# Attention and FFN block on one core: token setup and head 0 merged into one period with own orders for three engines

## What was changed

`prepare` and the period of head 0 become one period, whose orders on TensorE, ScalarE and VectorE are three new lists. Batch 1's A, B and C of head 0 and the score tiles 0 and 1 get new places; the last two context turns become groups (`Y`) of their own in the ring of banks, and the keys of both batches now stand ahead of the first score tile. GpSimd rotates batch 1's context and splits the value weights earlier, and rotates the three query chunks of batch 1, VectorE those of batch 0 (before, VectorE had chunks 0 and 1 of batch 0 and chunk 0 of batch 1, GpSimd the others). The number of operations of each kind stays the same.

```diff
...
-PREPARE = (("A", 0), ("B", 0, 0), ("B", 0, 1), ("B", 0, 2), ("K", 0, 0), ("K", 0, 1), ("A", 1), ("C", 0),
-           ("B", 1, 0), ("B", 1, 1), ("B", 1, 2))
+OPEN_PE = (
+    ("turn", "x", 2), ("turn", "x", 1), ("turn", "x", 3), ("turn", "x", 0), ("A", 0), ("turn", "k", 1),
+    ("turn", "x", 7), ("turn", "x", 5), ("turn", "x", 4), ("turn", "k", 0), ("turn", "x", 6), ("B", 0, 0),
+    ("B", 0, 1), ("B", 0, 2), ("A", 1), ("Y", 3), part(0, 3, ("C", 0)), part(1, 3, ("C", 0)), ("Y", 2),
+    part(2, 3, ("C", 0)), ("B", 1, 0), ("B", 1, 1), ("B", 1, 2), ("K", 0, 0), ("K", 1, 0), A0, ("K", 0, 1),
+    ("K", 1, 1), part(0, 3, ("C", 1)), part(1, 3, ("C", 1)), ("score", 0), ("score", 1), part(2, 3, ("C", 1)),
+    ("B", 0, 0, "next"), ("B", 0, 1, "next"), ("B", 0, 2, "next"), A1, ("T", 0, 0), ("score", 2), ("T", 0, 1),
+    ("score", 3), ("T", 1, 0), ("T", 1, 1), ("T", 2, 0), ("score", 4), ("T", 2, 1), ("T", 3, 0), ("T", 3, 1),
+    part(0, 3, C0), part(1, 3, C0), part(2, 3, C0), ("B", 1, 0, "next"), ("M",), ("B", 1, 1, "next"),
+    ("B", 1, 2, "next"), ("score", 5), ("score", 6), part(0, 8, V0), part(1, 8, V0), part(2, 8, V0), part(3, 8, V0),
+    part(4, 8, V0), part(5, 8, V0), part(6, 8, V0), part(7, 8, V0), ("T", 4, 0), ("T", 4, 1), ("T", 5, 0),
+    ("score", 7), part(0, 3, C1), ("O", 0, 0), ("T", 5, 1), ("T", 6, 0), part(1, 3, C1), part(2, 3, C1), ("O", 0, 1),
+    ("O", 0, 2), ("T", 6, 1), ("O", 0, 3),
+)
+OPEN_ACT = (
+    ("start root", 0), ("turn", "x", 2), ("turn", "x", 1), ("turn", "x", 3), ("turn", "x", 0), ("start root", 1),
+    ("values", 0), ("A", 0), ("turn", "k", 1), ("turn", "x", 7), ("turn", "x", 5), ("turn", "x", 4), ("turn", "k", 0),
+    ("turn", "x", 6), ("abs", 2), ("A", 1), ("values", 1), ("Y", 3), ("Y", 2), ("C", 0), ("K", 0, 0),
+    ("K", 1, 0), ("double", 0), A0, ("K", 0, 1), ("K", 1, 1), ("abs", 0), ("C", 1), ("exp", 0), ("double", 1), ("exp", 1), A1,
+    ("T", 0, 0), ("T", 0, 1), ("exp", 2), ("T", 1, 0), ("T", 1, 1), ("T", 2, 0), ("exp", 3), ("T", 2, 1), ("T", 3, 0),
+    ("T", 3, 1), C0, ("exp", 4), ("M",), ("exp", 5), ("abs", 1), V0, ("T", 4, 0), ("T", 4, 1), ("T", 5, 0),
+    ("exp", 6), ("T", 5, 1), ("T", 6, 0), C1, ("double", 0, "next"), ("T", 6, 1), ("exp", 7),
+)
+OPEN_DVE = (
+    ("count", 1), ("count", 0), ("count", 3), ("count", 2), ("variance", 0), ("inverse", 0), ("normed", 2),
+    ("normed", 1), ("normed", 3), ("count", 4), ("normed", 0), ("turn", "x", 2), ("turn", "x", 1), ("count", 6),
+    ("turn", "x", 3), ("turn", "x", 0), ("count", 7), ("count", 5), ("variance", 1), ("inverse", 1), ("normed", 5),
+    ("normed", 6), ("normed", 4), ("normed", 7), ("A", 0), ("turn", "k", 1), ("turn", "x", 7), ("turn", "x", 5),
+    ("turn", "x", 4), ("turn", "k", 0), ("B", 0, 0), ("B", 0, 1), ("turn", "x", 6), ("rotate", 0, 0),
+    ("rotate", 0, 1), ("A", 1), ("B", 0, 2), ("rotate", 0, 2), ("Y", 3), ("Y", 2), ("B", 1, 0), ("B", 1, 1), ("C", 0),
+    ("B", 1, 2), ("K", 1, 0), ("K", 0, 0), A0, ("K", 0, 1), ("K", 1, 1), ("max", 0), ("max", 1), ("C", 1),
+    ("B", 0, 0, "next"), ("B", 0, 1, "next"), ("B", 0, 2, "next"), A1, ("max", 2), ("T", 0, 0), ("T", 0, 1),
+    ("max", 3), ("T", 1, 0), ("T", 1, 1), ("T", 2, 0), ("max", 4), ("T", 2, 1), ("T", 3, 0), ("T", 3, 1),
+    ("B", 1, 0, "next"), ("B", 1, 1, "next"), C0, ("M",), ("max", 5), ("B", 1, 2, "next"), ("max", 6), V0,
+    ("T", 4, 0), ("T", 4, 1), ("T", 5, 0), ("O", 0, 0), ("T", 5, 1), ("T", 6, 0), ("O", 0, 1), C1, ("max", 7),
+    ("T", 6, 1), ("O", 0, 2), ("O", 0, 3),
+)
 
...
+        if self.first:
+            self.pe, self.act, self.dve = OPEN_PE, OPEN_ACT, OPEN_DVE
+        elif self.last:
...
-    def turned_high(self, act, n):
-        act.wait_ge(self.turned_full, n + 1)
-        self.nc.scalar.copy(self.target(n, "hi"), self.tile(n)).then_inc(self.turned_hi, 1)
-
-    def normalize(self, dve, b):
-
+    def turned_high(self, act, turn):
+        act.wait_ge(self.turned_full, TURNS.index(turn) + 1)
+        self.nc.scalar.copy(self.target(turn, "hi"), self.tile(turn)).then_inc(self.turned_hi, 1)
+
+    def link(self, dve, ins):
+
+        self.links += 1
+        ins.then_inc(self.chain, 1)
+        dve.wait_ge(self.chain, self.links)
+
+    def count(self, dve, u):
+        dve.wait_ge(self.x_loaded[u // 2], 16)
+        self.nc.vector.bn_stats(self.stats[:, u, :], self.t["acc"][:, u, :]).then_inc(self.stats_seen, 1)
+
+    def variance(self, dve, b):
         nc, half = self.nc, self.half(b)
-
-        def link(ins):
-
-            self.links += 1
-            ins.then_inc(self.chain, 1)
-            dve.wait_ge(self.chain, self.links)
-
+        dve.wait_ge(self.stats_seen, 1 + max(COUNTED.index(u) for u in range(b * U, (b + 1) * U)))
         for u in range(b * U, (b + 1) * U):
-            if u % 2 == 0:
-                dve.wait_ge(self.x_loaded[u // 2], 16)
-            nc.vector.bn_stats(self.stats[:, u, :], self.t["acc"][:, u, :]).then_inc(self.stats_seen, 1)
-        for u in range(b * U, (b + 1) * U):
-            dve.wait_ge(self.stats_seen, u + 1)
             ins = nc.vector.bn_aggr(self.mv[:, u, :], self.stats[:, u, :])
-        link(ins)
+        self.link(dve, ins)
         nc.vector.tensor_scalar(self.var_eps[:, half], self.mv[:, half, 1], EPS, None, ALU.add).then_inc(self.var_ready, 1)
-        inverse_deviation(nc, dve, self.var_eps[:, half], self.root[:, half], self.rstd[:, half], self.tmp[:, half],
-                          self.root_ready, b + 1, link)
-        for u in range(b * U, (b + 1) * U):
-            nc.vector.tensor_scalar(self.normed[:, u, :], self.t["acc"][:, u, :], self.mv[:, u, 0:1], self.rstd[:, u:u + 1],
-                                    ALU.subtract, ALU.mult).then_inc(self.normed_ready, 1)
-
-    def turned_low(self, dve, n):
-        dve.wait_ge(self.turned_hi, n + 1)
-        self.nc.vector.tensor_tensor(self.target(n, "lo"), self.tile(n), self.target(n, "hi").bitcast(F32),
+
+    def inverse(self, dve, b):
+        half = self.half(b)
+        inverse_deviation(self.nc, dve, self.var_eps[:, half], self.root[:, half], self.rstd[:, half], self.tmp[:, half],
+                          self.root_ready, b + 1, lambda ins: self.link(dve, ins))
+
+    def normed_row(self, dve, u):
+        self.nc.vector.tensor_scalar(self.normed[:, u, :], self.t["acc"][:, u, :], self.mv[:, u, 0:1], self.rstd[:, u:u + 1],
+                                     ALU.subtract, ALU.mult).then_inc(self.normed_ready, 1)
...
+    def four_turned(self, kind, k, out):
         for c in range(4):
             src = self.normed[:, k, c * P:(c + 1) * P] if kind == "x" else self.kv_cos[:, 4 * k + c, :]
-            mm = self.nc.tensor.transpose(self.turned[:, n % 4, c * P:(c + 1) * P], src, self.t["ident"][:])
-        mm.then_inc(self.turned_full, 1)
+            mm = self.nc.tensor.transpose(out[:, c * P:(c + 1) * P], src, self.t["ident"][:])
+        return mm
...
-            prepare(Period(Head(0), "prepare"))
+            prepare(Period(Head(0), "first"))
             period(Period(Head(0), "first"))
...
-                for lot in (WQ, WC, WRK):
+                load_lot(p.head.plus(1), WQ)
+                load_chunk(p.head, 0)
+                for lot in (WC, WRK):
                     load_lot(p.head.plus(1), lot)
 
             def period(p):
                 odd = p.head.number % 2
-                load_chunk(p.head, 0 if odd or p.first else 2)
+                if not p.first:
+                    load_chunk(p.head, 0 if odd else 2)
                 if odd:
                     load_key_pair(p.head.plus(1))
...
-                def rotate_here(b, c, rot_free):
-                    pool.wait_ge(group_read, p.emptied_at(("B", b, max(c, 1))))
-                    pool.wait_ge(rot_ready, CQ * b + c)
-                    rotate(p.head, b, c, rot_free)
+                def rotate_here(c):
+                    pool.wait_ge(group_read, p.emptied_at(("B", 1, max(c, 1))))
+                    pool.wait_ge(rot_ready, CQ + c)
+                    rotate(p.head, 1, c, p.full(("C", 0)))
 
                 start.identity(pool)
                 nc.gpsimd.memset(t["magic"][:], MAGIC)
@@ -849,18 +877,17 @@
                 start.rotate_context(pool, 0)
                 first_split(WC, start.first_loaded[WC])
                 first_split(WRK, start.first_loaded[WRK])
+                first_split(WVO, loaded)
+                start.rotate_context(pool, 1)
                 splits[PAIR](p.head)
-                rotate_here(0, 2, None)
                 start.values_low(pool, 0)
-                start.rotate_context(pool, 1)
-                first_split(WVO, loaded)
                 start.values_low(pool, 1)
                 pool.wait_ge(group_full, p.full(("A", 1)))
                 split_wq(p.head.plus(1))
-                pool.wait_ge(group_full, p.full(("B", 1, 2)))
+                rotate_here(0)
+                rotate_here(1)
+                rotate_here(2)
                 split_wc(p.head.plus(1))
```

(219 more changed lines are left out.)

15 lines of the change are left out of this document (11 added, 4 removed).

## The computation

```python
# x: (2, 512, 512), ctx_512: (2, 1024, 128); H=16 heads, K=128, D_CQ=384, R=64
def attention(hidden_q, kv_c, Wq, w_kc_q, w_kc_kv, W_qr, W_kr, Wo):
    q_hk = (hidden_q @ Wq.T).reshape(Bv, Sv, H, K)
    q_big = jnp.einsum('bshk,hkq->bshq', q_hk, w_kc_q)
    q_big = _apply_rope(q_big, sin_q, cos_q)
    kv_r = _apply_rope(kv_c, sin_k, cos_k)
    q_r = jnp.einsum('bshq,hqr->bhsr', q_big, W_qr)
    k_r = jnp.einsum('bld,hdr->bhlr', kv_r, W_kr)
    attn = jax.nn.softmax(jnp.einsum('bhsr,bhlr->bhsl', q_r, k_r), axis=-1)
    ctx_c = jnp.einsum('bhsl,bld->bhsd', attn, kv_r)
    ctx_lat = jnp.einsum('bhsd,hkd->bhsk', ctx_c, w_kc_kv)
    return ctx_lat.transpose(0, 2, 1, 3).reshape(Bv, Sv, H * K) @ Wo.T
x = x + attention(layernorm(x), ctx_512, ...)
# bit_linear: activations rounded to 8 bits by their row maximum, weights to -1, 0, 1 by their mean
x = x + bit_linear(silu(bit_linear(layernorm(x), gate_w, gate_b)) * bit_linear(layernorm(x), val_w, val_b), out_w, out_b)
```

## The kernel as it stood

| what | value |
|---|---|
| median of 3 executions | 942.2 us (941.69 to 944.32) |
| the profiled execution's own time | 943.72 us |
| its span in the profile | 941.9 us |
| TensorE busy | 864.8 us, 92% of the span |
| VectorE busy | 820.0 us, 87% |
| GpSimd busy | 547.2 us, 58% |
| ScalarE busy | 535.6 us, 57% |
| mean granted TensorE clock | 0.971 |

### One profiled run, no edit

How to read it: one execution, slowest core, us unless ns; L and a number is a source line. 1 busy time by engine, 2 the same in 40 slices (tenths; PEclk the granted TensorE clock), 3 DMA queues, 4 the chain that set the end, 5 groups by cost and what they waited for, 6 DMA issues and landing times.

```text
span 941.9 us, 15308 instructions
## 1 busy us (share of the span) xinstructions
PE 864.8 (92%) x4280; PEld 667.6 (71%) x4290; DVE 820.0 (87%) x1208; ACT 535.6 (57%) x897; POOL 547.2 (58%) x557
## 2 busy tenths in 40 slices
PE   3557999999999999999999999999999988678996
PEld 2434788888788888788888888888888877434443
DVE  6756899989998899889998999899899977789796
ACT  2225556655665566556655665575557558884332
POOL 5186656464646464656466555646574648777562
PEclk9778999999999999999999999999999989998999
DMA  8000111102110210111011101110111036610000
GB/s 310 0 20 29 56 47 43 36 28 68 26 35 24 64 46 15 35 53 47 14 52 36 47 14 52 47 36 21 44 47 36 25 124 252 232 44 12 23 23 34
DMA packets 25176, 51.75 MB, mean 55 GB/s; under 512 B 5440, under 2 KB 11840, under 8 KB 23872
## 3 DMA queue, kind: packets, MB, share of 16 engines
q1 hardware_dynamic: 24064, 49.36, 16.3%
q10 hardware_dynamic: 1088, 2.10, 0.6%
HBM read 49.35 MB, written 2.10 MB: 55 GB/s over the span
## 4 chain that ended last, share of the span: by engine, by line
PE 78%; DVE 7%; POOL 6%; ACT 4%; issue 3%; DMA 3%; POOLq 0%; ACTq 0%; DVEq 0%; SPq 0%
PE banks L1136 43%; PE scores L1219 11%; PE banks L1202 11%; PE banks L1173 4%; PE scores L1423 4%; PE banks L1438 2%; ACT ternary L1353 1%; DMA load<-in_pack 1%; POOL raw L1348 1%; ACT probs L937 1%; POOL rot_cos L823 1%; DMA acc<-in_x 1%; ACT pt_hi L921 1%; DMA raw<-in_gate_w 1%; DVE val L1489 1%
## 5 line engine op out<-in xcount | busy, mean ns | idle before, releaser
L823 POOL TENSOR_TENSOR rot_cos<-rot_cos,rot_sin 128x512 f32<-128x512 f32 x93 | 119.9, 1290 | 146.8 <-DVE rot_sin L1034 135.2
L937 ACT ACTIVATE probs<-scores,neg_max 128x1024 f32<-128x1024 f32 x128 | 143.9, 1125 | 74.7 <-DVE neg_max L1057 74.0
L1025 DVE TENSOR_TENSOR pt_lo<-banks,pt_hi 128x512 fp32r<-128x512 f32 x256 | 164.3, 683 | 11.3 <-ACT pt_hi L921 9.1
L921 ACT CAST pt_hi<-banks 128x512 fp32r<-128x512 f32 x256 | 138.2, 596 | 54.0 <-PE banks L1202 53.8
L1057 DVE TENSOR_REDUCE neg_max<-scores 128x1 f32<-128x1024 f32 x128 | 155.8, 1218 | 10.1 <-PE scores L1219 9.2
L1202 PE MATMUL banks<-ident,probs 128*128 128x128 f32 x1024 | 134.3, 274 | 7.2 <-DVE acc L1052 3.1
L1202 PEld LDWEIGHTS banks<-ident,probs 128*128 128x128 f32 x1024 | 119.5, 141 | 26.0 <-DVE acc L1052 3.9
L831 POOL TENSOR_TENSOR rot_lo<-rot_cos,rot_hi 128x512 fp32r<-128x512 f32 x93 | 119.9, 1289 | 7.8
L1136 PE MATMUL banks<-pt_hi,v_hi 128*128 128x512 f32 x256 | 101.9, 398 | 1.3 <-DVE pt_lo L1025 1.0
L1052 DVE SCALAR_TENSOR_TENSOR acc<-banks,inv,acc 128x512 f32<-128x512 f32 x128 | 92.6, 747 | 11.7 <-PE banks L1136 9.9
L1136 PE MATMUL banks<-pt_hi,v_lo 128*128 128x512 f32 x256 | 100.0, 390 | 0.0
(11 more groups left out here) (189 smaller groups left out, 1990.2 us busy)
## 6 DMA issues: line engine op xcount, KB each, us to landing
load<-in_pack SPq DMA_DIRECT2D x15, 320.0 KB, 2.9
raw_chunk<-in_out_w SPq DMA_DIRECT2D x8, 512.0 KB, 3.9
load<-in_pack SPq DMA_DIRECT2D x16, 256.0 KB, 2.7
raw_chunk<-in_gate_w SPq DMA_DIRECT2D x8, 512.0 KB, 3.6
raw_chunk<-in_val_w SPq DMA_DIRECT2D x8, 512.0 KB, 4.2
raw<-in_gate_w SPq DMA_DIRECT2D x4, 1024.0 KB, 7.3
raw<-in_val_w SPq DMA_DIRECT2D x4, 1024.0 KB, 5.3
raw<-in_out_w SPq DMA_DIRECT2D x4, 1024.0 KB, 5.3
```

What stands on the lines that cost most here:

```text
L823: nc.gpsimd.tensor_tensor(total, total, rot_sin[:, c, :], ALU.add).then_inc(rot_sum, 1)
L921: nc.scalar.copy(out, src).then_inc(group_hi, 1)
L937: nc.scalar.activation(probs[:, u % 2, :], scores[:, u % 2, :], ACT.Exp, bias=neg_max[:, u:u + 1], accum_out=sums[:, u:u + 1]).then_inc(ex ...
L1025: return nc.vector.tensor_tensor(pair[1], src, pair[0].bitcast(F32), ALU.subtract)
```

## Measured

Faster: a run takes 1.6% less time than it did.

The changed kernel takes 926.25 us (median of 4 executions, 925.09 to 934.11); the kernel before took 942.58 us on the same chip: the ratio is 0.9844, 95% interval 0.9815 to 0.9872, so 16.3 us faster. The profiled execution took 925.99 us.

The account below looks back on a forecast made before the run. The prediction took VectorE, with 50.6 us of work between 12 and 86.3 us, as the remaining bound; at 90% busy this saves 18.1 us: 942.2 - 18.1 = 924.1 us. It predicted 924 us, range 916 to 933 us.

Parts of the forecast that it names:

- GpSimd's order is the chain that holds the stretch: First 86 us: GpSimd waits 8.65 us before rotating batch 1's context; TensorE waits 7.69, 3.52 and 2.81 us.
- VectorE becomes the bound, at 90% busy: 56.2 us from 12 us to score tile 2: From 12 to 86.3 us: VectorE's 50.6 us of work, at an estimated 90% busy, takes 56.2 us, 18.1 us less.
- its margin for hand-overs: 12 to 86.3 us: some hand-overs between TensorE, ScalarE and VectorE stay, so 90% busy; 80% gives 63.3 us, 97% 52.2.
- Time won before 86.3 us reaches the end: Behind 86.3 us TensorE, busy 49.3 of 51.7 us, sets the pace, so earlier gains should reach the end unchanged.
- the sum: Whole kernel: 942.2 us before, less 18.1 us won in the opening, gives 924.1 us.
- C of batch 1 ahead of the scores waits for GpSimd's rotations: 946 us: Opening: query C waits for GpSimd's three rotations, score tiles 2 on start at 90, not 86.3 us; slower given 3%.

## Afterwards

### Why the prediction was right, and where its mechanism was not

**The main cause.** The change is 16.3 us faster because the new lists of TensorE, ScalarE and VectorE put batch 1's work in the opening of the kernel in an order in which TensorE hardly waits. From the first matmul of batch 1's query expansion to that of score tile 2 it needed 21.8 instead of 37.9 us; its longest wait there is 1.2 us, where waits of 7.69, 3.52 and 2.81 us stood before. GpSimd's early context rotation then keeps the stretch ahead of that one from growing. With the new lists and the new sharing of the query rotations alone, the rest of GpSimd's order as before, the kernel took 932.7 us (ratio to before 0.9901, 0.9867 to 0.9934): the same stage was already down to 22.1 us, but it began 6.3 us later than in the change, as TensorE waited 12.37 us for batch 1's context. With GpSimd's early context rotation and value split alone, ScalarE's value halves moved to match, the kernel took 941.0 us (0.9992, 0.9973 to 1.0011), with both 926.25 us (0.9844, 0.9815 to 0.9872). So GpSimd's order is worth 6.4 us by medians with the new lists, and with the old ones nothing that is clear of the noise.

**"GpSimd's order is the chain that holds the stretch."** The step that failed. The trace before named GpSimd for each long wait of TensorE there (7.69, 3.52 and 2.81 us), and the prediction took that for the chain. At score tile 0 it was only the later of two waits: GpSimd's low half of the values was done at 63.75 us, VectorE's low halves of the turned context at 62.1 us. With GpSimd's work early, score tile 0 began at 62.3 instead of 63.8 us, since VectorE's list, left as it was, began these low halves only at 60.9 us. The early rotation also held up VectorE, so that batch 1's query projection (A) started 3.3 us later. With two context turns and their halves moved ahead as well, score tile 0 began at 55.0 us and the kernel took 936.1 us. A smaller misreading goes with this step: 77.45 us is where the last third of batch 1's rotated query (C) starts, its first third started at 72.22 us.

**"VectorE becomes the bound, at 90% busy: 56.2 us from 12 us to score tile 2."** Right in size, for a partly wrong reason, and in that by luck. Measured were 57.9 us (69.85 - 12), at 94% busy: 35.10 us to 48.06 and 19.31 behind it, 54.4 in all. But before, the same list of work was 50.6 us. The 3.8 us more are VectorE standing still: four operations beside GpSimd took 2.21, 2.83, 2.45 and 2.47 us, the first two of a kind that takes 0.69, the third of one that takes 0.43. The last is a normalization of one token tile; four took 1.92 us before. (Before, some of this stood in the 50.6 us too: 2.71 and 1.30 us for two operations of one rotation, and 1.60 us for an operation on 128x4 elements that takes 0.17 elsewhere.) By the work alone VectorE was at most 50.6 / 57.9 = 87% busy. The estimate came out because its margin for hand-overs was wide enough for a loss that it did not name.

**The collision.** The prediction counted GpSimd's earlier work as free for VectorE. It is not: with the two low halves of the values (5.54 us on GpSimd) moved away from VectorE's rotations, an add of 512 columns fell from 2.83 to 0.68 us, TensorE reached the rotated query (C) of batch 0 at 39.2 instead of 43.1 us, and the first stage, from 12 us to batch 1's query expansion (B), fell from 36.1 to 31.8 us. So the collision is why that stage is no shorter in the change than before (36.1 and 36.4 us), though A of batch 1 already starts at 32.6 instead of 40.0 us. The Trainium skill, SBUF — State Buffer, section "Who interferes with whom", says that a VectorE instruction with two SBUF inputs contends with a GpSimd instruction that reads SBUF, that one in a mode that uses both of VectorE's ports contends with GpSimd too, and that one with at most one SBUF input outside those modes does not. The trace agrees: the adds of two SBUF operands took up to 2.83 us, those with a PSUM operand stayed at 0.68 us.

**"Time won before 86.3 us reaches the end."** Right for the change: the context product (V) of batch 0 started 16.9 us earlier (86.81 instead of 103.74), the first FFN matmul 18.0 us earlier (805.67 instead of 823.63), and the span is 17.7 us shorter (924.2 instead of 941.9). It is no law. With GpSimd's two low halves of the values moved to the end of its opening work, which made the kernel 923.8 us, 5.0 us were won at score tile 2 and 3.3 at V: behind a wait of 2.5 us six matmuls and more ran at half clock (0.63 us each instead of 0.39), and the stretch took 8.3 us at a granted clock of 0.79 where the changed kernel took 6.7 us at 1.00 behind a wait of 2.4 us. The Trainium skill, TensorE: Matmul & The Clock Gate, section "Part 1: The HAM clock gate", says that the moment at which the clock changes depends on the phase of a monitor that runs free of the kernel, which is in line with two fates behind nearly the same idle time; the runs do not prove it.

**The clock in the sum.** The prediction left it out. In the stage that shrank, from batch 1's query expansion to score tile 2, the granted clock went from 0.73 to 0.91, and TensorE's busy time from 20.75 to 19.01 us, though the query projection of the next head's batch 1 (12 matmuls) and batch 0's keys (6 matmuls) are now in it; the two context turns (1.97 us) and one of two turns of probabilities are out. So the shorter waits went along with a higher clock, worth a part of the gain that no run takes apart.

**"C of batch 1 ahead of the scores waits for GpSimd's rotations: 946 us."** Did not come. The last two matmuls of that group waited 0.23 us; GpSimd's nine operations, 52.3 to 62.9 us, were done as TensorE got there, though behind score tiles 0 and 1 (60.8 us on) and not ahead of them, as the prediction had it.

**What stays open.** With GpSimd's order and the context turns ahead the stage from batch 1's query expansion to score tile 2 is 25.1 us, in the change 21.8. Which of the other moves gives these 3.3 us (all three rotations of batch 1 on GpSimd, ScalarE's C ahead of the exponentials, keys ahead of the scores) was not taken apart. Nor is it known why single executions of the reordered kernels scatter more (the one with GpSimd's order and the two context turns ahead 931.0 to 941.32 us, before 940.12 to 945.04 us beside it). One trace shows a candidate: where the second half of batch 0's tokens came in 1.9 us late, at 10.15 us, VectorE's four normalizations met GpSimd's context rotation and took 4.96 instead of 1.92 us. Whether that is what scatters the others was not tested.

### What to carry to other kernels

The releaser in a row is the last of the waits at that place, so ask when each other operand was ready before you book the whole wait as gain; fixed lists on several engines have to be moved together. When work of GpSimd is moved into a gap, look at what VectorE does there: here operations on SBUF alone stood still and were counted as busy (0.69 us grew to 2.83), and those that drain PSUM did not (0.68 us). Compare the time between two events of the program, not the spans of two profiled executions, when single executions scatter by several us.

### What the runs showed of the hardware

- VectorE adding 128x512 float32 from SBUF to SBUF: 0.69 us alone, 2.21 and 2.83 us beside GpSimd operations of 2.4 to 2.8 us; the same on a PSUM tile 0.68 us in both cases. The stalled operation ended 0.3 to 0.6 us behind GpSimd's record.
- GpSimd pays as well: two low halves of 1024 columns took 5.54 us beside VectorE's operations on SBUF alone and 4.77 us beside its operations on PSUM.
- The granted clock fell behind an idle time of 2.52 us in one kernel and not behind 2.36 us in another, with the same matmuls ahead; the same 26 matmuls then took 8.3 instead of 6.7 us.
